# An attention block whose first stage is taken by groups of heads, with its preparation inside the steps

### Which function is being tuned?

```python
# first block, for each batch
q, k_t, v_t = heads(x @ W_q), heads(text @ W_k), heads(text @ W_v)
probs_t  = softmax(q @ k_t.T * scale)
text_out = probs_t @ v_t
scores   = q @ heads(ip @ W_k_ip).T * scale
qsem     = l2norm(probs_t @ text)
fused    = scores + 0.5 * (qsem @ l2norm(ip).T)
ip_out   = (softmax(fused) * spatial_mask) @ heads(ip @ W_v_ip)
x = (text_out + ip_out) @ W_out + b_out + x
# second block
n = layer_norm(x); x = x + attention(n, n)
n = layer_norm(x); x = x + attention(n, context)
x = geglu_ff(layer_norm(x)) + x
```

### What does the change do?

- The 40 steps of a batch go through the four tiles of a group of heads before the next group (`where0`). Ahead of the first scores only group 0's keys and queries are made; nineteen pieces (names that begin with 0) make the rest in steps -1 to 18. The Gram part of GV is made right after the context's transposes, and x and the weights are loaded in the order of need.
- In a step with a piece, TensorE puts the piece ahead of the product, and the transpose of the small tail behind it; the tail has semaphores and an evacuation of its own.
- The tail and the layer norms are cut into shorter operations spread over more steps, later ones for the second batch; the tail's wide operations are on GpSimd instead of VectorE.
- The square root (Sqrt on ScalarE) becomes Ln and Exp with a Newton step on VectorE, out of one table that is loaded by name.
- One feed-forward chunk's Gelu, product and back product are inside the last steps of cross-attention.

The diff, cut to its core:

```diff
-AT_L0 = {22: ("T_m_0",), 23: ("T_t_0",), 25: ("F_0",), 26: ("x_0_0",), 27: ("x_0_1",), 30: ("n1_m_0",),
-         31: ("n1_t_0",), 34: ("k_0",), 35: ("q_0",)}
-AT_SELF = {4: ("T_m_1", "T_t_1"), 5: ("F_1",), 8: ("x_1_0",), 9: ("x_1_1",), 12: ("n1_m_1",), 13: ("n1_t_1",),
-           50: ("n2_m_0",), 51: ("n2_t_0",), 76: ("K_0",), 77: ("Q_0",), 78: ("V_0",)}
-AT_CROSS = {9: ("n2_m_1",), 10: ("n2_t_1",), 28: ("n3_m_0",), 29: ("n3_t_0",)}
+AT_L0 = {-1: ("0kt",), 1: ("0qt",), 2: ("0K_2",), 3: ("0Q_0_2",), 4: ("0K_3",), 5: ("0Q_0_3",), 6: ("0K_4",),
+         7: ("0Q_0_4",), 8: ("0VB",), 9: ("0qm",), 10: ("0VT",), 11: ("0Q_1_0",), 12: ("0VW",), 13: ("0V_1",),
+         14: ("0Vt_1",), 15: ("0Q_1_1",), 16: ("0Q_1_2",), 17: ("0Q_1_3",), 18: ("0Q_1_4",), 22: ("T_m_0",),
+         23: ("T_t_0",), 29: ("F_0",), 30: ("x_0_0",), 31: ("x_0_1",), 35: ("n1_m_0",), 36: ("n1_t_0",),
+         37: ("k_0",), 38: ("q_0",)}
+AT_SELF = {8: ("T_m_1",), 9: ("T_t_1",), 16: ("F_1",), 17: ("x_1_0",), 20: ("x_1_1",), 28: ("n1_m_1",),
+           29: ("n1_t_1",), 56: ("n2_m_0",), 57: ("n2_t_0",), 76: ("K_0",), 77: ("Q_0",), 78: ("V_0",)}
+AT_CROSS = {10: ("n2_m_1",), 11: ("n2_t_1",), 30: ("n3_m_0",), 31: ("n3_t_0",)}
 LAST_TURNS = ("n3_m_1", "n3_t_1")
...
-    out = [(n, 5) for k in range(HALF0, STEPS0) for n in turns0(k)]
+    out = [(n, 5) for k in range(-1, STEPS0) for n in turns0(k)]
     late = [n for z in range(CROSS_AT + LAST2) for part in turns1(z) for n in part] + list(LAST_TURNS)
     out += [(n, 6 + k % 2) for k, n in enumerate(late)]
-    return [(n, b, "act" if n[0] in "TFv" else "dve") for n, b in out]
+    return [(n, b, "act" if n[0] in "TFv" or n.split("_")[0] in ("0Q", "0V", "0VT", "0VW") else "dve") for n, b in out]
+
+
+def where0(k):
+
+    b, r = divmod(k, HALF0)
+    return b, r % QT, r // QT
 
 
...
-        USES = [("cT0", "act"), ("cT1", "act"), ("x_m0", "act"), ("x_t0", "dve"), ("x_m1", "act"), ("x_t1", "dve"),
-                ("ipT", "dve"), ("km", "dve"), ("kt", "dve"), ("qm_0", "dve"), ("qt", "dve"), ("K0_0", "dve"),
-                ("Q0_0_0", "act"), ("K0_1", "dve"), ("Q0_0_1", "act"), ("GV_0", "act"), ("GVt_0", "dve")]
-        USES += [(f"{n}_{g}", e) for g in range(2, G4) for n, e in (("K0", "dve"), ("Q0_0", "act"))]
-        USES = [(n, e, k % 8) for k, (n, e) in enumerate(USES)]
-        LATER = [("qm_1", "dve"), ("VB_0", "dve"), ("VB_1", "dve"), ("VT_0", "act"), ("VT_1", "act"), ("VW_0", "act"),
-                 ("VW_1", "act"), ("GV_1", "act"), ("GVt_1", "dve")] + [(f"Q0_1_{g}", "act") for g in range(G4)]
-        USES += [(n, e, 4 + k % 4) for k, (n, e) in enumerate(LATER)]
+        USES = [("cT0", "act", 0), ("cT1", "act", 1), ("G_0", "act", 2), ("x_m0", "act", 4), ("x_t0", "dve", 5),
+                ("ipT", "dve", 0), ("x_m1", "act", 6), ("x_t1", "dve", 7), ("G_1", "act", 3), ("km", "dve", 1),
+                ("qm_0", "dve", 4), ("K0_0", "dve", 5), ("V_0", "act", 7), ("Q0_0_0", "act", 6), ("GVt_0", "dve", 4),
+                ("K0_1", "dve", 7), ("Q0_0_1", "act", 6)]
...
+            def tail_text(b):
+
+                pool.wait_ge(tail_ready, 4 * b + 1)
+                pool.tensor_tensor(TX[:, :, :, :], sta[:, b * QT:(b + 1) * QT, :, 2:2 + D0], wide(h2, D0), ALU.mult)\
+                    .then_inc(tx_ready, 1)
+
+            def tail_fused(b):
+                k = slice(b * QT, (b + 1) * QT)
+                pool.wait_ge(tail_ready, 4 * b + 2)
+                link(pool.tensor_tensor(f1[:, :, :, :], sta[:, k, :, 2 + D0:2 + D0 + NIP], wide(h1, NIP), ALU.mult))
+                pool.tensor_tensor(f2[:, :, :, :], f1[:, :, :, :], sta[:, k, :, 2 + D0 + NIP:ST], ALU.add)\
+                    .then_inc(fused_ready, 1)
+
+            def tail_shift(b):
+                pool.wait_ge(tail_ready, 4 * b + 3)
+                pool.wait_ge(fused_ready, b + 1)
+                pool.tensor_tensor(f1[:, :, :, :], f2[:, :, :, :], wide(h2, NIP), ALU.subtract).then_inc(f_ready, 1)
+
+            def tail_masked(b):
+                pool.wait_ge(tail_ready, 4 * b + 4)
+                pool.tensor_tensor(f1[:, :, :, :], f2[:, :, :, :], wide(h3, NIP), ALU.mult).then_inc(fn_ready, 1)
+
...
+            def power(out_, tmp, in_, p):
+
+                nonlocal roots
+                roots += 1
+                act.activation(tmp, in_, ACT.Ln).then_inc(act_step, 1)
+                act.wait_ge(act_step, roots)
+                act.activation(out_, tmp, ACT.Exp, scale=p).then_inc(root_ready, 1)
+
+            act.preload_act_table_set("natural_log_exp_and_others")
...
+            gelu(1)
+            act.preload_act_table_set("natural_log_exp_and_others")
             norm_root(3, 1)
-            act.activation(scrap[:, :], ident[:, 0:1], ACT.Gelu)
-            for f in range(2):
-                gelu(f)
+            gelu(2)
             norm_tails(3, 1)
-            for f in range(2, 2 * FCH):
+            for f in range(3, 2 * FCH):
                 if f == 4:
...
+            def refine(r, tmp, of):
+
+                link(dve.tensor_tensor(tmp, r, r, ALU.mult))
+                link(dve.tensor_tensor(tmp, tmp, of, ALU.mult))
+                link(dve.tensor_scalar(tmp, tmp, -0.5, 1.5, ALU.mult, ALU.add))
+                link(dve.tensor_tensor(r, r, tmp, ALU.mult))
...
-                if z == 0:
-                    tail_text(1)
-                if z == 2:
-                    tail_fused(1)
-                if z == 4:
-                    tail_masked(1)
-                if z == 10:
-                    norm_rows(1, 1, "x_1_1")
+                if z == 6:
+                    tail_sums(1)
+                if z == 8:
+                    tail_norms(1)
+                if z == 9:
+                    tail_scale(1)
                 if z == 11:
+                    tail_max(1)
+                if z == 14:
+                    tail_masks(1)
+                if z == 18:
+                    norm_stats(1, 0, "x_1_0")
+                if z == 21:
+                    norm_stats(1, 1, "x_1_1")
+                    norm_var(1)
+                if z == 23:
+                    norm_refine(1, 1)
+                if z in (24, 25):
+                    norm_apply(1, z - 24)
+                if z in (47, 48):
+                    norm_stats(0, z - 47, f"o_{PAIRS - 1}_{z - 47}")
+                if z == 49:
+                    norm_var(0)
+                if z == 51:
+                    norm_refine(2, 0)
+                if z in (52, 53):
+                    norm_apply(0, z - 52)
...
+            def turn_tail0(k):
                 pe.wait_ge(p0t_ready, k + 1)
-                if turns0(k - 2):
-                    freed(pe, turns0(k - 2)[-1])
-                pe.transpose(bank45[:, 1, 0:P], P0t[:, k % 2, :, :], ident[:, :]).then_inc(t0_ready, 1)
+                if turns0(k - 1):
+                    freed(pe, turns0(k - 1)[-1])
+                if k >= 1:
+                    pe.wait_ge(pt0t_ready, k)
+                pe.transpose(bank45[:, 1, 0:P], P0t[:, k % 2, :, :], ident[:, :]).then_inc(t0t_ready, 1)
 
...
-                    put(name)
+                if turns0(k):
+                    pe.wait_ge(pt0t_ready, k + 1)
+                    for name in turns0(k):
+                        put(name)
+                    mix0(k)
+                    turn_tail0(k + 1)
+                else:
+                    if k + 1 < STEPS0:
+                        turn_tail0(k + 1)
+                    mix0(k)
 
```

More of the change, by code:

```diff
@@ L518, in _ @@
                         .then_inc(bias_added, 1)
[L519 to L523, removed]
+                if 22 <= k < 28:
+                    split_weights(0, 2 * (k - 22))
+                    split_weights(0, 2 * (k - 22) + 1)
+                if 31 <= k < 37:
+                    split_weights(1, 2 * (k - 31))
+                    split_weights(1, 2 * (k - 31) + 1)
+                if k == 20:
+                    tail_text(0)
+                if k == 24:
+                    tail_fused(0)
+                if k == 26:
+                    tail_shift(0)
+                if k == 28:
+                    tail_masked(0)
+                if k == 37:
                     add_bias(1, 0)
@@ L583, in _ @@
[L583 to L604, removed]
+            grams0(1)
@@ L645, in after_turn @@
                 kind, *at = name.split("_")
-                if kind == "T" and at[0] == "m":
+                if kind == "0kt":
+                    copy(ktH[:, :], ready(act, name)[0:CT, 0:B * T]).then_inc(hi_ready, 1)
+                elif kind == "0qt":
+                    copy(qtH[:, :], ready(act, name)[0:B * CT, :], scale=D0 ** -0.5).then_inc(hi_ready, 1)
+                elif kind == "0qm":
+                    copy(qcH[:, S:N], ready(act, name), scale=D0 ** -0.5).then_inc(hi_ready, 1)
+                elif kind == "0Q":
+                    b, g = int(at[0]), int(at[1])
+                    copy(QT0[:, g, b * S:(b + 1) * S], ready(act, name)).then_inc(freed_act, 1)
+                elif kind == "0V":
```

(181 more changed lines are left out.)

397 lines of the change are left out of this document (206 added, 191 removed).

### What did one profiled run look like?

One profiled execution on the slowest core, in us unless ns is written; L12 is line 12 of the kernel. 1 busy time (PEld: TensorE's weight loads), 2 busy tenths in 40 slices (PEclk: granted clock), 3 DMA queues, 4 the chain that ended last, 5 costly groups with the idle time before them and its releaser, 6 DMA issues.

```text
span 768.0 us, 13744 instructions
## 1 busy us (share of the span) xinstructions
PE 704.1 (92%) x4596; PEld 511.1 (67%) x4596; DVE 509.7 (66%) x1425; ACT 444.8 (58%) x1397; POOL 328.9 (43%) x406
## 2 busy tenths in 40 slices
PE   7889989796898999999988999999999999999887
PEld 4469988684565655565654565565777888778676
DVE  3528896777677777777767777765576666666442
ACT  2559996765555655555664555564565555555431
POOL 2002322122554775747544756552444555454200
PEclk9969999997799999999989999999999999999989
DMA  3100010010010101101010102000411122100001
GB/s 96 18 13 26 2 46 1 1 47 0 1 37 1 44 10 37 31 16 46 9 38 0 46 17 61 21 1 10 130 50 50 49 69 66 42 20 10 1 1 34
DMA packets 31523, 22.97 MB, mean 30 GB/s; under 512 B 7170, under 2 KB 31230, under 8 KB 31454
## 3 DMA queue, kind: packets, MB, share of 16 engines
q1 hardware_dynamic: 31454, 22.10, 10.5%
HBM read 21.43 MB, written 0.66 MB: 29 GB/s over the span
## 4 chain that ended last, share of the span: by engine, by line
PE 52%; DVE 20%; ACT 20%; issue 6%; DMA 1%; SPq 0%; POOL 0%; DVEq 0%; ACTq 0%
ACT pr L700 9%; PE bank L1286 5%; DVE nmax L1041 5%; DVE pT L1034 4%; PE bank L1303 4%; PE bank L1438 4%; PE bank L1452 3%; PE bank L1423 3%; PE bank L1410 3%; ACT P L721 3%; PE bank L1483 2%; PE bank L1477 2%; PE bank L1377 2%; PE bank L1273 2%; PE bank L1513 2%
## 5 line engine op out<-in xcount | busy, mean ns | idle before, releaser
L495 POOL TENSOR_SCALAR pr<-pr,rden 128x512 f32<-128x512 f32 x80 | 147.4, 1843 | 152.7 <-DVE rden L1025 152.7
L700 ACT ACTIVATE pr<-bank,nmax 128x512 f32<-128x512 f32 x160 | 108.5, 683 | 137.8 <-DVE nmax L1041 137.8
L1041 DVE TENSOR_REDUCE nmax<-bank 128x1 f32<-128x512 f32 x160 | 102.4, 681 | 2.5 <-PE bank L1410 1.8
L721 ACT ACTIVATE P<-bank,nmax 128x154 f32<-128x154 f32 x160 | 60.0, 388 | 65.0 <-DVE nmax L1058 65.0
L1438 PE MATMUL bank<-pT,vS 128*64 128x512 f32 x320 | 87.2, 623 | 8.6 <-ACT oT L558 6.3
L500 POOL TENSOR_TENSOR P<-P,rden 128x616 f32<-128x616 f32 x40 | 48.6, 1216 | 98.5 <-DVE rden L1046 98.5
L1423 PE MATMUL bank<-ident,pr 128*128 128x128 f32 x640 | 85.0, 276 | 3.4 <-POOL pr L495 1.6
L1423 PEld LDWEIGHTS bank<-ident,pr 128*128 128x128 f32 x640 | 74.5, 142 | 13.9 <-POOL pr L495 6.8
L430 POOL COPY P0t<-P 128x128 f32<-128x128 f32 x40 | 11.8, 294 | 130.5 <-ACT P L612 130.5
L951 DVE TENSOR_TENSOR X<-X,bank 128x320 f32<-128x320 f32 x84 | 40.5, 482 | 37.2 <-PE bank L1303 31.7
L1286 PE MATMUL bank<-GV,PT 128*128 128x162 f32 x320 | 60.7, 312 | 0.5 <-DVE sta L892 0.5
(11 more groups left out here) (256 smaller groups left out, 1687.7 us busy)
## 6 DMA issues: line engine op xcount, KB each, us to landing
w_o<-in_L_xattn_a_wo SPq DMA_DIRECT2D x20, 160.0 KB, 2.3
raw_q<-in_L_xattn_a_wq SPq DMA_DIRECT2D x20, 128.0 KB, 2.0
wkx<-in_L_xattn_a_wk SPq DMA_DIRECT2D x10, 256.0 KB, 2.9
wvx<-in_L_xattn_a_wv SPq DMA_DIRECT2D x10, 256.0 KB, 3.2
rawt_q<-in_L_xattn_a_wq SPq DMA_DIRECT2D x60, 32.0 KB, 1.9
raw_k<-in_L_xattn_a_wk SPq DMA_DIRECT2D x10, 128.0 KB, 2.1
raw_v<-in_L_xattn_a_wv SPq DMA_DIRECT2D x10, 128.0 KB, 2.1
rawt_k<-in_L_xattn_a_wk SPq DMA_DIRECT2D x30, 32.0 KB, 1.8
```

Source lines behind the costliest of these rows:

```text
L495: pool.tensor_scalar(p, p, rden[:, u % 2, 0, j:j + 1], None, ALU.mult).then_inc(norm_ready, 1)
L700: act.activation(pr[:, u % 2, h, j, :], bank[s % 3], ACT.Exp, bias=nmax[:, u % 2, h, j:j + 1], accum_out=den[:, u % 2, h, j:j + 1]).then_i ...
L721: ins = act.activation(P2[:, w % 3, i, 0:T], bank[s % 3][:, j * T:(j + 1) * T], ACT.Exp, bias=nmax2[:, w % 3, i:i + 1], accum_out=den2[:, ...
L1041: dve.tensor_reduce(nmax[:, u % 2, h, j:j + 1], bank[s % 3], AX.X, ALU.max, negate=True)\
```

### What were the times without the change?

| | |
|---|---|
| time, median of 3 runs | 767.11 us (766.31 to 767.73) |
| profiled execution, its own time | 769.76 us |
| its span | 768.0 us |
| TensorE busy | 704.1 us (92%) |
| TensorE weight loads | 511.1 us (67%) |
| VectorE busy | 509.7 us (66%) |
| ScalarE busy | 444.8 us (58%) |
| GpSimd busy | 328.9 us (43%) |
| chain that ended last | TensorE 52%, VectorE 20%, ScalarE 20%, issue 6% |

### What was expected?

It took the preparation's chain to bound the start, and TensorE, with ScalarE close behind, the steps. Savings of 14 (first block), 8 (fill), 3 (norms) and 4 (end) sum to 29 us, giving 738 us, between 722 and 755.

### Faster or slower?

Run time went down by 4.1%.

The changed kernel takes 736.06 us (median of 4 runs, 735.4 to 738.25), the kernel before 766.71: a ratio of 0.9589, 95% interval 0.9564 to 0.9613, so 4.1% faster. The profiled executions differ by 31.5 us (spans 736.5 and 768.0).

A forecast was written before the change was run, and what follows sets the result against it.

The forecast's parts named there:

- The start: Ahead of the first block's steps: only one group's keys and queries needed first, first value product near 31 us, 26 earlier.
- The pieces: In the first block's steps: 28 pieces at a new cost of 1.2 us each, 34 us in all.
- Why a piece is cheap: In the first block's steps: standing before the value product, which covers its evacuation, a piece costs 1.2 us, not 2.4.
- the way to the other side: First block's steps: pieces saturate ScalarE, 28 at the old 2.4 us cost 67, kernel takes 771 us; chance of slower 0.07.
- The fill: From 175 to 200 us: second half's tail in short pieces after the fill, and one table, take 8 us off.
- One table: At the fill: one table for Exp and Ln, counted with the deferred tail in the 8 us off.
- The norms: At the norms between stages: 3 us off.
- The end: At the kernel's end, where TensorE is busy 35.83 of 46 us: 4 us off.
- The first block: Preparation and steps together: the stage ends near 31 + 95 + 34 = 160 us, 14 saved.

### Why the prediction came out right, and where its steps missed

Predicted were 738 us with 29 saved; measured 736.06 with 30.7 saved. The main cause is the first block: its preparation (the keys, queries and tables that later steps need) moved into its steps, together with the new order of a step. In the new order TensorE does a piece (a part of the preparation or of a later stage, set into a step) ahead of the step's value product, in the old one behind it. With both put back the kernel took 749.47 us, 13.4 more. Moving the preparation pays only in the new order: with the old order put back alone and the preparation left inside, the kernel took 749.54. The new order with the preparation put back ahead of the steps took 744.43, about 5 us less than with both put back, but its four executions lay between 738.13 and 747.14. The second cause is the feed-forward chunk at the end: with it put back behind cross-attention the kernel took 743.69, 7.6 more.

The other 10 us are what is left if these two prices add, which no run tested. From the kernel before to the one with both first-block parts put back, the traces show the start 4.0 us shorter, the steps 2.0, the fill (the first self-attention steps, before TensorE is fully fed) 6.5 and cross-attention 2.2, and the rest of self-attention 1.4 longer; these are single executions, and that of the kernel before took 3 us more than its median. The edits behind these (loads in the order of need, an early Gram product, groups of heads, one table, short operations on GpSimd) were not taken apart one by one.

- **The start (26 us earlier, first value product near 31).** Right, and a little too small: it came 30.1 us earlier, at 27.2. The work did return, as forecast: 18 pieces in the steps cost 18.1 us.
- **The pieces (28 at 1.2 us, 34 in all).** The sum was right: 129.7 us of steps less 95.2 for forty bare steps of 2.38 is 34.5. The parts were not even, and their errors cancelled: about 1.0 us for a piece of preparation, and 16.0 / 9 = 1.8 for one of the nine late ones, read from the kernel that had only those in its steps.
- **Why a piece is cheap (it stands ahead of the value product, which covers its evacuation; the old order costs 2.4).** The direction was right, the size was not. With the old order put back a piece cost 0.4 us more, not 1.2 more: 25.1 / 18 = 1.4 for one of preparation, 20.0 / 9 = 2.2 for a late one. The 2.4 read from the kernel before belonged to late pieces. So the way to the other side, 771 us with every piece at the old price, was too dear as well; the changed kernel with the old order took 749.54. That it is the evacuation that the product covers fits TensorE's idle time in the steps (14.1 us in the old order, 7.5 in the new), but was not shown by itself.
- **The fill (8 off by the deferred tail and one table).** The stretch lost 7.2 us, but this step failed in its reason. With the second batch's tail (what turns its heads' results into rows) put back to the fill, the fill grew by 3.2 us and the rest of self-attention shrank by 3.8; the kernel took 735.9, the same. Fill and self-attention together gained only 4.4 (369.3 to 364.9), not 8. The one table, put alone into the kernel before, shortened the fill by 1.5 (23.2 to 21.7 in one trace).
- **One table.** 18 loads became 4. In the kernel before, that part alone gained 2.8 us. In the changed kernel 18 loads put back, each pair with a Sqrt directly ahead of Ln, cost 18.6, about 1.0 us each. So the table by itself gave little of the gain from the old kernel, while the changed kernel with loads in it kept only some 13 us of the gain (754.63 beside 767.55). Whether less slack or the other place of the loads made them dearer stays open.
- **The norms (3 off).** Cross-attention got 2.2 us shorter, close; no run put the norms back alone.
- **The end (4 off).** Mis-sized: 7.4 us. Before, TensorE stood 5.3 us between its last output product and the first back product and then ran at half clock, where eight matmuls took 2.50 us; now they follow at once and take 1.09. Of the 7.4 us, 5.3 are idle time and 2.1 shorter matmuls.

That the total came out 2 us from the forecast is in part luck. The first block saved 17.6 us for 14 and the end 7.4 for 4, which made up for the fill's gain that was given back (4.4 for 8) and the norms (2.2 for 3).

The Trainium skill ("ScalarE: Activation LUTs", section "Table sets: the hidden batching unit") says that Exp followed by Sqrt needs two loads and Ln followed by Exp only one, as one set holds both. The trace agrees: 18 loads before, 4 after, of 1.283 us each.

### What carries over to other kernels?

Preparation that runs ahead of a full loop can be worth moving into it even though each piece adds to the loop; work out both sides, and look first at what a piece costs in the loop's order: here a piece of preparation cost 1.4 us in one order, where moving it gained nothing, and 1.0 in the other, where it gained 8.4 us (by the medians; 2 to 11 over the executions). What a part is worth depends on the kernel around it: 16 table loads taken out of the old kernel gave 0.2 us each, and 18 put into the new one, in other places, cost 1.0 each, so such prices cannot be carried from one kernel to the other, and they need not add up to the gain. A deferral out of a half-empty stretch into a full one was given back here in full; count the stages behind it too.

### What did the runs show of the hardware?

- A table load stopped ScalarE for about its own length only. With the loads put back, a Sqrt ended at 97.53 us, the load started at 97.54, and the next function began at 98.84, 1.30 us later, the load itself taking 1.283. The Trainium skill ("ScalarE: Activation LUTs", section "What ACT_TABLE_LOAD costs") puts a switch at about 2.66 us, a drain included; here the measurement decides, and it shows no such second part.
- With the feed-forward chunk put back, TensorE stood 5.4 us without work at the end, and its next eight back products took 2.50 us in place of 1.09, twice and more, at a granted clock of 0.50: of its two levels (1.2 and 2.4 GHz) the lower. Over the whole program the same number of matmul records took 17.1 us less at a mean clock of 0.993 than at 0.968.
- A low clock also came where TensorE was mostly busy: with the preparation put back ahead of the steps it worked 30.84 of 35 us there at a mean clock of 0.71, after 14.20 of 20.5 us at full clock. Of the four executions of that kernel the fastest, 738.13 us, had a mean clock of 0.993 over its span, and the slowest, 747.14, had 0.976.
- The tail's wide operations take longer on GpSimd than on VectorE: 1.30 us for 0.83 (128 x 640), 0.76 for 0.49 (128 x 320); no run here priced that by itself.
